# In-degrees of a four-layer graph network: taken early from comparisons of the edge tables' keys, instead of by column sums of the count matrix

## The chip, the cores and the metric

The kernel runs on one core of a Trainium2 chip. The metric is device time in microseconds (us), from several executions. A profile of one execution gives the timeline of each engine: TensorE (PE, matmuls), VectorE (DVE), ScalarE (ACT), GpSimd (POOL) and SyncE (SP, which issues most DMAs and waits for their semaphores).

## The reference

A graph of 3125 nodes with 256 features and 50000 edges, sorted by destination. Each of four layers takes for every node the mean of its sources' features over its in-degree:

```python
def _sage_conv(x, src, dst, Wl, Wr, b):
    n = x.shape[0]
    agg = jax.ops.segment_sum(x[src], dst, num_segments=n)
    deg = jax.ops.segment_sum(jnp.ones_like(dst, dtype=x.dtype), dst, num_segments=n)
    mean = agg / jnp.maximum(deg, 1.0)[:, None]
    return mean @ Wl + x @ Wr + b
...
    h = jax.nn.relu(_sage_conv(x, src, dst, Wl1, Wr1, b1))
    h = jax.nn.relu(_sage_conv(h, src, dst, Wl2, Wr2, b2))
    h = jax.nn.relu(_sage_conv(h, src, dst, Wl3, Wr3, b3))
    return _sage_conv(h, src, dst, Wl4, Wr4, b4)
...
h = jnp.maximum(_layernorm(x, axis=-1), 0.0)
x = x + _L0_gnn_ref(h, edge_index, ...)
```

The widths of the layers are 256, 256, 128, 256 and 256.

## The kernel before

**The product.** The scatter-add is a matrix product. A count matrix `counts` (source node by destination node, fp16, 25 tiles of 128 sources) is built on the chip, and each layer multiplies the features, split into a high and a low fp16 part (`H`), by it. Destinations are cut into seven chunks of 512 nodes; chunk 6 is the tail of 53. A layer works through the chunks in the order 5, 6, 4, 3, 2, 1, 0 (`ORDER`); I call the work on one chunk a round, 0 to 6.

**Filling the count matrix.** A chunk's columns are made from its edges in windows of destinations. For each step of a window VectorE makes one-hots of sources and keys (lines 1438 and 1445, by comparison with constants), TensorE multiplies them into a PSUM bank (line 2072), and ScalarE copies the bank into `counts` (line 1794). The first chunk is made before round 0 (32 pairs of windows, `FILLS[-1]`; the banks are used in turn, in pairs of `window_ps` and `agg_ps`); the others are made inside layer 1, woven between the matmuls of the product (line 2241). The function `script` spreads them over a round's 25 tiles, and every engine's program walks the same script, so that the written order of each engine is fixed: dictionaries such as `between`, `first_round` and `second_round` say behind which window or tile (k) of a round a further piece of work stands.

**The rest of layer 1.** Round q scales its sum by the reciprocal in-degrees of its 512 nodes (`scale_agg`, line 1536, from the tile `rdeg`, a row that is the same on all partitions), multiplies by the weights (`lin_part`, 2135; `narrow_part`, 2184), and splits, turns and stores the new features one round later (`relu`, `high_part`, `low_part` at line 1557, SyncE's transposes). Inside the fill and round 0 TensorE also ranks the edges (line 1950), selects the table rows (`select_edges`, 1989), turns layer 1's input (`h0_turn`, 2017) and multiplies it by its own weights (2029, copied by ScalarE at 1775).

**The in-degrees.** They are made in two ways. For rounds 0 to 2, `add_degrees` (line 2263) multiplies the finished columns of `counts` by ones, 2 columns to a matmul, 25 tiles for each 128 nodes; VectorE clamps and inverts them (`degrees`, 1582 and 1584), TensorE turns them into a row (`turn_degrees`, 2291), and ScalarE copies it to `rdeg` (1818). For rounds 3 to 6, `cut_steps` (line 1510) compares every edge's key with the node numbers of its window and one more, so that the difference of two neighbouring columns, summed over the edges by TensorE (`sum_cuts`, line 2279), is the degree. VectorE brings the sum to `rdeg` with the maximum of 1 (`take_degrees`, 1518); SyncE stores the row to DRAM (845), loads it as columns (847), VectorE inverts 128 x 4 (`invert_degrees`, 1523), SyncE stores the columns (850) and loads them as a row on all partitions (853), all in `turn_degree_row` of the round. SyncE's issues stand in one order, so each waits for those ahead; `double_tail` (822) copies the tail rows of `counts` that a round's last tile needs. Windows with very many edges would be made in another way (`heavy_windows`); with this input none are.

## Time and profile before

| | us |
|---|---|
| median of 3 runs | 664.43 |
| lowest, highest | 664.3, 667.71 |
| span of the profiled execution | 659.6 |
| TensorE busy in it | 622.7 (94%) |
| VectorE busy | 276.2 (42%) |
| ScalarE busy | 179.1 (27%) |

The stages by the trace, in us from the start of the span: loads and edge tables to 15; the first fill 15 to 50; round 0 from 54, round 1 from 106, round 2 from 130, round 3 from 165, round 4 from 202, round 5 from 240, round 6 from 278; layers 2 to 4 from about 312 to the end. A row of a timeline gives the start, the time from the first instruction's start to the last one's end, engine, line, operation, output<-input with shapes and the number of instructions in the group; in square brackets stands the idle time of the engine ahead of it and what ended it. Matmuls overlap each other by a part of their time, so the start of the next row tells more than the length. A granted clock of 1.00 is TensorE's full clock.

### The profile page before, as it was taken

To read this page: it belongs to the slowest core of one execution; us is meant where nothing else is said; L and a number is where in the kernel's file an instruction comes from. 1 tells how busy PE (TensorE), PEld (TensorE's weight loads), DVE (VectorE), ACT (ScalarE), POOL (GpSimd) and SP (SyncE) were. 2 spreads that over 40 slices of the span, in tenths; PEclk is the share of its full clock that TensorE was granted. 3 is DMA by queue.
4 is the path that set the end of the run, shared out by engine and by line. 5 is a ranking of instruction groups with operands and counts; after the bars stand their busy time and mean duration, and the time that the engine had idled before them with its cause. 6 is when DMAs were issued, how large, how long until landed. Compare 5 with 4: busy or idle time off the path is not lost.

```text
span 659.6 us, 10093 instructions
## 1 busy us (share of the span) xinstructions
PE 622.7 (94%) x4071; PEld 345.0 (52%) x4072; DVE 276.2 (42%) x526; ACT 179.1 (27%) x381; POOL 42.8 (6%) x91
## 2 busy tenths in 40 slices
PE   5679998899999899998999999899999999999998
PEld 4436555555554455553444444444445555646686
DVE  6978877678788779711212121111120100101011
ACT  3886854265643623210111011121110000000000
POOL 8002300000000000000000000000001011010110
PEclk9977999999999999999999999999999999999999
DMA  8301200510231122242534431445430223032030
GB/s 265 95 0 49 79 1 2 183 51 6 69 33 52 34 52 65 50 136 48 160 87 117 122 85 45 101 111 144 120 121 1 54 70 112 0 112 83 30 113 33
DMA packets 63526, 50.98 MB, mean 77 GB/s; under 512 B 35510, under 2 KB 48347, under 8 KB 63480
## 3 DMA queue, kind: packets, MB, share of 16 engines
q1 hardware_dynamic: 63124, 49.74, 26.6%
q8 instruction: 32, 0.52, 0.3%
q0 software_dynamic: 240, 0.37, 0.2%
q10 hardware_dynamic: 116, 0.24, 0.1%
q14 instruction: 14, 0.11, 0.1%
HBM read 28.15 MB, written 16.60 MB: 68 GB/s over the span
## 4 chain that ended last, share of the span: by engine, by line
PE 78%; DMA 7%; DVE 7%; ACT 3%; issue 2%; SPq 1%; POOL 1%; DVEq 0%; ACTq 0%; POOLq 0%
PE agg_ps L2241 27%; PE window_ps L2241 18%; PE lin_ps L2159 6%; PE lin_ps L2176 5%; PE window_ps L2072 4%; PE lin_ps L2135 3%; DMA rdeg_d<-newH 3%; PE lin_ps L2029 2%; PE window_ps L2217 2%; PE agg_ps L2217 2%; DMA rdeg_d<-rdeg 2%; DVE early L1445 1%; PE lin_ps L2263 1%; ACT counts L1794 1%; PE lin_ps L2184 1%
## 5 line engine op out<-in xcount | busy, mean ns | idle before, releaser
L2241 PE MATMUL agg_ps<-counts,H 128*128 128x512 f16 (+3 forms) x1026 | 235.0, 355 | 1.6 <-DVE aggT L1536 1.5
L2241 PEld LDWEIGHTS agg_ps<-counts,H 128*128 128x128 f16 (+1 forms) x1026 | 79.2, 98 | 56.6 <-issue 10.8
L1794 ACT ACTIVATE counts<-window_ps 128x400 f16<-128x400 f32 x150 | 73.6, 507 | 64.5 <-PE window_ps L2072 50.6
L1438 DVE TENSOR_TENSOR counts<-early 128x2048 f16<-128x2048 bf16 x66 | 77.9, 1215 | 6.3 <-PE window_ps L2072 4.8
L2241 PE MATMUL window_ps<-counts,early 128*128 128x512 f16 (+2 forms) x346 | 77.6, 379 | 0.0
L2241 PEld LDWEIGHTS window_ps<-counts,early 128*128 128x128 f16 (+1 forms) x346 | 33.7, 98 | 41.5 <-issue 3.4
L2241 PE MATMUL window_ps<-counts,H 128*128 128x512 f16 (+2 forms) x291 | 55.3, 346 | 0.0
L1536 DVE SCALAR_TENSOR_TENSOR aggT<-agg_ps,columns,rdeg 128x512 f32<-128x512 f32 (+1 forms) x27 | 16.9, 659 | 81.2 <-PE agg_ps L2241 62.6
L2072 PEld LDWEIGHTS window_ps<-counts 128*128 128x128 f16 x412 | 30.8, 99 | 34.3 <-issue 4.6
L1438 DVE TENSOR_TENSOR early<-early 128x1024 f16<-128x1024 bf16 (+1 forms) x69 | 43.8, 684 | 7.4 <-PE window_ps L2072 5.9
L2241 PE MATMUL agg_ps<-counts,early 128*128 (+4 forms) x297 | 46.5, 314 | 0.0
L2072 PE MATMUL window_ps<-counts 128*128 128x100 f16 x412 | 41.4, 210 | 2.0 <-DVE counts L1438 1.8
L2241 PEld LDWEIGHTS window_ps<-counts,H 128*128 128x128 f16 x291 | 24.9, 97 | 29.2 <-issue 1.5
L2072 PE MATMUL window_ps<-early 128*128 128x100 f16 (+1 forms) x256 | 33.2, 227 | 7.3 <-DVE early L1445 5.3
L1100 POOL TENSOR_TENSOR newH<-newH,plan 128x256 f32<-128x256 f32 (+1 forms) x25 | 17.4, 726 | 347.0 <-DMA newH<-in_x_dram 347.0
L2072 PEld LDWEIGHTS window_ps<-early 128*128 128x128 f16 x256 | 21.6, 101 | 34.0 <-ACT counts L1794 6.9
L1840 ACT ACTIVATE newT<-newT,columns 128x512 f32<-128x512 f32 (+1 forms) x21 | 13.4, 663 | 92.3 <-DVE newT L1672 65.8
L1536 DVE SCALAR_TENSOR_TENSOR aggT<-window_ps,columns,rdeg 128x512 f32<-128x512 f32 (+1 forms) x13 | 9.0, 712 | 67.2 <-PE window_ps L2241 64.3
L1557 DVE SCALAR_TENSOR_TENSOR partsT<-newT,columns,partsT 128x512 f16<-128x512 f32 (+1 forms) x16 | 10.6, 662 | 58.4 <-ACT partsT L1854 58.3
L2241 PEld LDWEIGHTS agg_ps<-counts,early 128*128 128x128 f16 (+1 forms) x297 | 22.1, 97 | 24.3 <-issue 1.1
L1658 DVE TENSOR_TENSOR newT<-lin_ps,newH 128x512 f32<-128x512 f32 (+1 forms) x11 | 7.3, 666 | 51.0 <-PE lin_ps L2159 51.0
L2135 PE MATMUL lin_ps<-aggT,W 128*128 128x512 f32 (+1 forms) x56 | 25.1, 564 | 3.0 <-DVE aggT L1536 3.0
(241 smaller groups left out, 631.9 us busy)
## 6 DMA issues: line engine op xcount, KB each, us to landing
selfT<-hT_d SPq DMA_DIRECT2D x18, 512.0 KB, 4.2
hT_d<-newT SPq DMA_DIRECT2D x12, 512.0 KB, 4.5
rdeg<-rdeg_d SPq DMA_DIRECT2D x22, 256.0 KB, 4.1
counts<-in_x_dram SPq DMA_DIRECT2D x6, 512.0 KB, 7.9
hT_d<-counts SPq DMA_DIRECT2D x6, 512.0 KB, 3.4
newH<-in_x_dram SPq DMA_DIRECT2D x6, 512.0 KB
out_dram<-newT SPq DMA_DIRECT2D x5, 512.0 KB
hT_d<-newT SPq DMA_DIRECT2D x6, 256.0 KB, 3.9
```

The lines of the kernel that those rows point to most:

```text
L1100: nc.gpsimd.tensor_tensor(x4[0:q, i, :], x4[0:q, i, :], b4rows[0:q, :], ALU.add).then_inc(x4_biased, 1)
L1438: v.tensor_tensor(hots_of(group).rearrange("p r a (n d) -> p r a n d", d=2), pairs.unsqueeze(1).unsqueeze(1).broadcast_to([P, n, 2, P // 2 ...
L1536: v.scalar_tensor_tensor(out=aggT[:, h, 0:n], in0=(agg_ps, window_ps)[bank][:, h, 0:n], scalar=unscale[:, l - 1:l], in1=rdeg[:, 0:n], op0= ...
L1794: a.activation(counts[:, :, 2 * w * WIN:2 * (w + 1) * WIN].rearrange("p t (a w) -> p a t w", a=2), window_bank(FILL_AT[w])[:, 0:2 * KEYS]. ...
L1840: a.activation(newT[:, h, 0:n], source, ACT.Relu, bias=bT[:, bias + h:bias + h + 1]).then_inc(relu_done[l], 1)
L2029: last = m(h0_ps(j)[h][:, 0:n], W14[:, 1, k, h * P:(h + 1) * P], x_T[c][:, k, 0:n], start=(k == 0), stop=(k == 1))
L2072: m(window_bank(at)[:, key0:key0 + keys], one_src, one_key, start=(j == 0), stop=(j == STEPS[w] - 1)).then_inc(hot_used, 1)
L2135: last = m(lin_ps[:, h, 0:n], W14[:, 0, k, h * P:(h + 1) * P], aggT[:, k, 0:n], start=(k == 0), stop=(k == 1))
L2159: last = m(lin_ps[0:rows_, g, i * D:(i + 1) * D], h, w, start=(j == 0), stop=(j == len(ops) - 1))
L2176: last = m(lin_ps[:, h, 0:n], w, r, start=(i == 0), stop=(i == len(ops) - 1))
L2217: last = m((agg_ps, window_ps)[bank][:, h, cols], tile[:, part, h * P:(h + 1) * P], counts[0:rows_, k, c * CH + g * HALF_CH:c * CH + (g + ...
L2241: last = m((agg_ps, window_ps)[bank][:, h, 0:n], tile[:, part, h * P:(h + 1) * P], counts[0:rows_, k, chunk_cols(c, n)], start=first and p ...
```

## The change

All in-degrees are now made from comparisons, by `cut_steps`, `sum_cuts` and the trip through DRAM. `add_degrees`, `degrees`, `turn_degrees`, `copy_degrees` and GpSimd's clearing of `rdeg` are gone. The comparisons stand in rows of `counts` that are not in use yet. Chunk 5's sums are made in the first fill, those of chunks 4 and 6 at the start of round 0, and those of chunks 3 to 0 are compared in round 1 and summed in round 2. ScalarE, not VectorE, takes each sum out of PSUM as one row of one partition; the clamp to 1 is part of `invert_degrees`. The last four chunks share one load and one store of columns (128 x 16). `rdeg` has further columns for the tail chunk, and each round's row is loaded when the round before has been scaled. The ranking of the low edges, one set of own products and the plan of the heavy windows move behind the whole first fill, and the bank in which the ranks stand changes.

```diff
-            first_round = {0: lambda: (h0_moments(3), bases_late(2)), 1: lambda: (degrees(0), h0_low_part(2)),
+            first_round = {0: lambda: (cut_steps(1), cut_steps(2), h0_moments(3), bases_late(2)), 1: lambda: h0_low_part(2),
...
-                           12: lambda: h0_low_part(4), 13: lambda: h0_shift(5), 15: lambda: h0_low_part(5),
+                           12: lambda: (invert_degrees(1), h0_low_part(4)), 13: lambda: h0_shift(5), 15: lambda: h0_low_part(5),
...
-                            20: lambda: copy_turned(1, 0, 0)}
+                            16: lambda: (cut_steps(3), cut_steps(4)), 20: lambda: copy_turned(1, 0, 0),
+                            21: lambda: (cut_steps(5), cut_steps(6))}
...
+            def take_degrees(i):
+
+                c = CUT_ORDER[i]
+                part, row_ = degree_row(c)
+                if i == 3:
+                    act.wait_ge(rows_kept, 16 * 2 * SPAN)
+                act.wait_ge(cuts_summed, i + 1)
+                bank = lin_ps[:, 0, :] if i == 2 else degree_ps
+                a.activation(row_, bank[part, 0:size_of(c)[0]], ACT.Copy).then_inc(degrees_taken, 1)
...
             def select_edges():
 
+                pe.wait_ge(degrees_taken, 1)
                 pe.wait_ge(lo_made, 2)
...
                     if l == 1 and not last:
+                        if q == 2:
+                            sp.wait_ge(rdeg_columns_stored, 16 * 4)
+                        if q != 1:
+                            load_place_rdeg(2 if q == 0 else q + 1)
                         double_tail(q + 1)
...
+                        if l == 1 and q == 1:
+                            for i in range(3, NCH):
+                                store_degree_row(i)
+                            sp.wait_ge(degree_row_stored, 16 * NCH)
+                            load_degree_columns(list(range(NCH - 3)))
                         if by_dma(q):
                             move_turned(q)
                         if l == 1 and not last:
                             store_H(q)
+                        if l == 1 and q == 1:
+                            sp.wait_ge(degree_inverted, 3)
+                            store_rdeg_columns(list(range(NCH - 3)))
...
-            between = {4: lambda: select_edges(), 12: lambda: h0_turn(0), 18: lambda: own_products(0),
-                       27: lambda: h0_turn(1), 28: lambda: (rank_low(), own_products(1))}
-            first_round = {3: lambda: turn_bases(), 4: lambda: h0_turn(2), 7: lambda: own_products(2),
+            between = {2: lambda: sum_cuts(0), 4: lambda: select_edges(), 12: lambda: h0_turn(0), 18: lambda: own_products(0),
+                       27: lambda: h0_turn(1)}
+            first_round = {1: lambda: (sum_cuts(1), sum_cuts(2)), 3: lambda: turn_bases(), 4: lambda: h0_turn(2), 7: lambda: own_products(2),
...
                 pe.wait_ge(window_stored, filled_after(q - 1))
-                if q < BY_STEPS:
-                    add_degrees(q)
-                else:
-                    if q < NCH - 1:
-                        sum_cuts(q)
+                if q == 1:
+                    pe.wait_ge(own_copied, 2 * IN_LIN)
+                elif q > 1:
                     pe.wait_ge(low_done[1], q - 1)
...
+                    if q == 2 and k in LATE_SUM_K:
+                        sum_cuts(3 + LATE_SUM_K.index(k))
```

`LATE_SUM_K` is (2, 6, 10, 14), ScalarE's copies stand one tile later each, and the late inversion at tile 23 of round 2.

**In the first fill**, TensorE's order around window 4. Before: the first four windows, the selection of the edge rows, the next windows.

```order
L2072 MATMUL agg_ps<-early 128x200 [waits hot_made]
L2072 MATMUL agg_ps<-early 128x200
L1989 MATMUL degree_ps<-ident,counts 128x98 [waits consts_made,lo_made]
L1989 MATMUL degree_ps<-ident,counts 128x98 x3
L1989 MATMUL turn_ps<-ident,counts 128x98 x4
L2072 MATMUL window_ps<-early 128x200 [waits window_stored]
L2072 MATMUL window_ps<-early 128x200 [waits hot_made]
```

The same place now, on TensorE; line 2337 is `sum_cuts`, 2068 the selection, 2151 the windows' steps.

```order
L2337 MATMUL degree_ps<-counts,newH 128x512 [waits lo_made,cuts_made]
L2337 MATMUL degree_ps<-counts,minus_one 128x512
L2151 MATMUL agg_ps<-early 128x200 x2
L2151 MATMUL agg_ps<-early 128x200 [waits hot_made]
L2151 MATMUL agg_ps<-early 128x200
L2068 MATMUL degree_ps<-ident,counts 128x98 [waits consts_made,lo_made,degrees_taken]
L2068 MATMUL degree_ps<-ident,counts 128x98 x3
L2068 MATMUL turn_ps<-ident,counts 128x98 x4
L2151 MATMUL window_ps<-early 128x200 [waits window_stored]
L2151 MATMUL window_ps<-early 128x200 [waits hot_made]
```

The sums stand between the second and the third window, and the selection, which writes the same bank, has one more wait, for `degrees_taken`. ScalarE's order there now, where line 1868 is the copy of a window and 1895 the taking of the sums:

```order
L1832 ACTIVATE H<-counts 128x4x256 [waits h0_made_first]
L1868 ACTIVATE counts<-window_ps 128x2x25x8 [waits hot_used]
L1868 ACTIVATE counts<-agg_ps 128x2x25x8 [waits hot_used] x2
L1895 ACTIVATE counts<-degree_ps 1x512 [waits cuts_summed]
L1868 ACTIVATE counts<-window_ps 128x2x25x8 [waits hot_used] x2
L1868 ACTIVATE counts<-agg_ps 128x2x25x8 [waits hot_used]
```

The taking stands behind the copies of windows 0 to 3, and so the selection does too.

**Between rounds 1 and 2**, VectorE before: the low part of round 0's features, two steps of one-hots, the scaling of round 1's sum, the degrees of round 2.

```order
L1557 SCALAR_TENSOR_TENSOR partsT<-lin_ps,columns,partsT 128x512 [waits high_done_1]
L1120 TENSOR_LOAD heavy [waits plan_made]
L1438 TENSOR_TENSOR counts<-early 128x8x256 [waits h0T_stored_3,h0T_stored_4,h0T_stored_2,h0T_stored_5,h0T_stored_1,h0T_stored_6,h0T_stored_0,hot_used,step_sources,step_tables]
L1438 TENSOR_TENSOR counts<-early 128x8x256 [waits hot_used]
L1536 SCALAR_TENSOR_TENSOR aggT<-agg_ps,columns,rdeg 128x53 [waits agg_done_1,lin_done_1,rdeg_made]
L1536 SCALAR_TENSOR_TENSOR aggT<-agg_ps,columns,rdeg 128x53 [waits agg_done_1]
L1582 TENSOR_SCALAR newH<-lin_ps 128x4 [waits degree_done]
L1584 RECIPROCAL newH<-newH 128x4 [waits dve_order]
```

VectorE now:

```order
L1645 SCALAR_TENSOR_TENSOR partsT<-lin_ps,columns,partsT 128x512 [waits high_done_1]
L1596 TENSOR_TENSOR counts<-early,cut_at 128x640 [waits cuts_summed,lo_made,step_tables]
L1596 TENSOR_TENSOR counts<-early,cut_at 128x640
L1596 TENSOR_TENSOR counts<-early,cut_at 128x750
L1596 TENSOR_TENSOR counts<-early,cut_at 128x935
L1596 TENSOR_TENSOR counts<-early,cut_at 128x80
L1596 TENSOR_TENSOR counts<-early,cut_at 128x40
L1596 TENSOR_TENSOR counts<-early,cut_at 128x240 x2
L1194 TENSOR_LOAD heavy [waits plan_made]
L1514 TENSOR_TENSOR counts<-early 128x8x256 [waits h0T_stored_3,h0T_stored_4,h0T_stored_2,h0T_stored_5,h0T_stored_1,h0T_stored_6,h0T_stored_0,hot_used,step_sources,step_tables]
L1514 TENSOR_TENSOR counts<-early 128x8x256 [waits hot_used]
L1624 SCALAR_TENSOR_TENSOR aggT<-agg_ps,columns,rdeg 128x53 [waits agg_done_1,lin_done_1,rdeg_tail_loaded]
L1624 SCALAR_TENSOR_TENSOR aggT<-agg_ps,columns,rdeg 128x53 [waits agg_done_1]
```

All comparisons for the last four chunks stand ahead of the one-hots and of the scaling. TensorE at the same place, before:

```order
L2241 MATMUL agg_ps<-counts,H 128x53 [waits tail_doubled] x2
L1120 TENSOR_LOAD heavy [waits plan_made]
L2263 MATMUL lin_ps<-newH,counts 128x2 [waits low_done_1,window_stored,step_tables]
L2263 MATMUL lin_ps<-newH,counts 128x2 x99
L2241 MATMUL agg_ps<-counts,H 128x512 [waits agg_scaled_1]
L2241 MATMUL agg_ps<-counts,H 128x512
L2072 MATMUL window_ps<-counts 128x100 [waits hot_made,window_stored]
```

and now:

```order
L2313 MATMUL agg_ps<-counts,H 128x53 [waits tail_doubled] x2
L1194 TENSOR_LOAD heavy [waits plan_made]
L2313 MATMUL agg_ps<-counts,H 128x512 [waits low_done_1,agg_scaled_1,window_stored,step_tables]
L2313 MATMUL agg_ps<-counts,H 128x512
L2151 MATMUL window_ps<-counts 128x100 [waits hot_made,window_stored]
```

The 100 matmuls with 2 columns are gone, and the first product of round 2 follows on the last one of round 1.

**SyncE in round 2 and at the start of round 3**, now: 868 stores a row of sums, 881 loads the columns, 885 stores them inverted, 896 loads a round's row, 854 is `double_tail`, 848 loads layer 1's input and 910 stores new features.

```order
L910 DMA hT_d<-newT 256x1x53 [waits relu_done_1]
L868 DMA rdeg_d<-counts 1x512 [waits degrees_taken] x4
L881 DMA newH<-rdeg_d 128x16x1 [waits degree_row_stored]
L917 DMA H_d<-newH 128x256 [waits turn_moved_1,turn_copied_1]
L885 DMA rdeg_d<-newH 128x16x1 [waits degree_inverted]
L896 DMA rdeg<-rdeg_d 128x512 [waits rdeg_kept,agg_scaled_1,rdeg_columns_stored]
L854 DMA counts<-counts 53x512 [waits chunk_begun]
L848 DMA selfT<-hT_d 128x2x512 [waits own_added]
L910 DMA hT_d<-newT 256x1x512 [waits relu_done_1]
```

Before, the four rows of columns were stored and loaded in rounds 3 to 6, one in each; now one load and one store of 128x16 stand in round 2, and the row of round 3 and its `double_tail` stand behind the store's landing.

## Rows read from the trace of the kernel before

**Rows 1.** TensorE's timeline, rounds 3 to 6: start, us, instruction, [idle before <- releaser].

```profile
183.47 0.34 PE L2072 MATMUL turn_ps<-counts 128*128 128x100 f16 x4 [0.73 <-DVE counts L1438]
...
221.54 0.26 PE L2072 MATMUL window_ps<-counts 128*128 128x100 f16 x2 [1.47 <-DVE counts L1438]
...
251.69 0.31 PE L2072 MATMUL window_ps<-early 128*128 128x100 f16 x3 [0.92 <-DVE early L1438]
...
311.90 2.38 PE L2135 MATMUL lin_ps<-aggT,W 128*128 128x512 f32 x5 [2.97 <-DVE aggT L1536]
```

**Rows 2.** TensorE's timeline in the first fill, around window 4.

```profile
17.59 0.86 PE L1989 MATMUL degree_ps<-ident,counts 98*128 98x98 f16 x4
...
18.82 0.61 PE L2072 MATMUL window_ps<-early 128*128 128x200 f16 x2
```

**Rows 3.** ScalarE's timeline: a copy of windows in the fill, and a 128x512 copy.

```profile
19.89 0.89 ACT L1794 ACTIVATE counts<-agg_ps 128x400 f16<-128x400 f32 x2
...
103.57 0.60 ACT L1818 ACTIVATE rdeg<-degree_ps 128x512 f32<-128x512 f32 x1 [0.41 <-PE degree_ps L2291]
```

**Rows 4.** VectorE's timeline in the fill, at the group before which window 4 stands.

```profile
19.30 0.74 DVE L1445 TENSOR_TENSOR early<-early 128x384 f16<-128x384 bf16 x2 [0.78 <-PE window_ps L2072]
```

**Rows 5.** TensorE's timeline, end of the first fill and start of round 0.

```profile
40.35 5.71 PE L1950 MATMUL degree_ps<-counts,newH 98*128 98x512 f16 x16 [0.68 <-DVE counts L1208]
...
50.03 3.34 PE L2263 MATMUL lin_ps<-newH,counts 128*128 128x2 f16 x100 [1.98 <-ACT counts L1794]
...
54.12 0.71 PE L2072 MATMUL window_ps<-early 128*128 128x200 f16 x3
```

**Rows 6.** ScalarE's timeline, end of the first fill.

```profile
46.94 0.32 ACT L1775 ACTIVATE counts<-lin_ps 128x53 f32<-128x53 f32 x2 [2.22 <-PE lin_ps L2029]
```

**Rows 7.** TensorE's timeline, end of round 0 and start of round 1.

```profile
102.45 1.08 PE L2291 MATMUL degree_ps<-newH 128*128 128x128 f32 x8
...
105.98 0.93 PE L2263 MATMUL lin_ps<-newH,counts 128*53 128x2 f16 x25 [1.67 <-issue]
...
107.42 1.09 PE L2017 MATMUL window_ps<-newH,counts 128*128 128x128 f32 x8 [0.30 <-DVE newH L1584]
```

**Rows 8.** TensorE's timeline, start of round 2.

```profile
126.44 3.22 PE L2263 MATMUL lin_ps<-newH,counts 128*128 128x2 f16 x100
```

**Rows 9.** VectorE's timeline, start of round 2.

```profile
125.55 0.75 DVE L1557 SCALAR_TENSOR_TENSOR partsT<-lin_ps,columns,partsT 128x512 f16<-128x512 f32 x1 [4.67 <-ACT partsT L1854]
126.44 2.36 DVE L1438 TENSOR_TENSOR counts<-early 128x2048 f16<-128x2048 bf16 x2
```

**Rows 10.** Line 1510, VectorE's comparisons for the late cuts, by form: ns min/median/max.

```profile
L1510 DVE TENSOR_TENSOR partsT<-early,cut_at x5: 239/824/1125, 160.4 to 279.7; 128x640 f16<-128x640 bf16 x2, 128x750 f16<-128x750 bf16 x1, 128x935 f16<-128x935 bf16 x1, 128x80 f16<-128x80 bf16 x1
L1510 DVE TENSOR_TENSOR newH<-early,cut_at x3: 193/401/402, 279.9 to 280.3; 128x240 f16<-128x240 bf16 x2, 128x40 f16<-128x40 bf16 x1
```

**Rows 11.** TensorE's timeline, the starts of rounds 3 and 6.

```profile
162.73 1.46 PE L2241 MATMUL agg_ps<-counts,H 128*128 128x512 f16 x6
...
165.01 0.59 PE L2241 MATMUL agg_ps<-counts,H 128*128 128x512 f16 x2
...
278.27 0.96 PE L2241 MATMUL agg_ps<-counts,H 128*128 128x512 f16 x3 [0.82 <-DVE aggT L1536]
```

**Rows 12.** VectorE's timeline, a reciprocal of round 4 and the last scaling of layer 1.

```profile
220.19 0.18 DVE L1523 RECIPROCAL newH<-newH 128x4 f32<-128x4 f32 x1 [3.68 <-DMA newH<-rdeg_d]
...
310.34 1.41 DVE L1536 SCALAR_TENSOR_TENSOR aggT<-agg_ps,columns,rdeg 128x512 f32<-128x512 f32 x2 [12.56 <-DMA rdeg<-rdeg_d]
```

**Rows 13.** SyncE's timeline, the column store of round 3.

```profile
182.25 0.38 SPq L850 DMA_DIRECT2D rdeg_d<-newH  x1
```

**Rows 14.** SyncE's waits in the whole span: us in total, times, longest.

```profile
SPq L853 <- DMA rdeg_d<-newH: 36.0, 4, 9.7
```

**Rows 15.** Stretch after that store: length, busy us of each engine (instructions), PEclk, DMA share.

```profile
183.00:183.50 0.50, 0.03 (x1) 0.06 (x2) 0.50 (x2) 0.00 (x0) 0.00 (x0) 1.00 0.49 4
```

**Rows 16.** The same view at the start of round 0.

```profile
55.00:60.00 5.00, 5.00 (x29) 2.50 (x28) 3.58 (x16) 3.67 (x12) 0.00 (x0) 0.67 0.39 130
```

355 lines of the change are left out of this document (179 added, 176 removed).

## The prediction

> **What bounds the kernel now.** I read the views from the whole to the places that the change touches: first the busy shares (the table of the profile section: TensorE has work in nearly all of the span, VectorE and ScalarE in less than half), then TensorE's timeline of layer 1 for its waits, then VectorE's, ScalarE's and SyncE's timelines at those waits. All of the change lies in layer 1, before about 315 us; layers 2 to 4 keep their instructions, so their half of the span is taken as it is. In layer 1 TensorE sets the pace except at four kinds of place: the first fill (15 to 50 us), where a chain TensorE → ScalarE → VectorE → TensorE turns through four PSUM banks; the seams between rounds; one wait per late round that VectorE hands on while it waits for the reciprocal's trip through DRAM; and the end of layer 1. The reader should see in [rows 1] what there is to win in rounds 3 to 6: 0.73, 1.47, 0.92 and 2.97 us. So an edit counts if it changes TensorE's own work, or what is late at a seam. The profiled span is 659.6 us and the median run 664.43, 4.8 more; I make the sum against the span and add 4.8.
>
> **The fill (+3.5 us).** Before, TensorE ran the selection of the edge rows at 17.59, and window 4 began 1.23 us later, at 18.82 [rows 2]. Now the selection shares its bank with the first cut sums and waits until ScalarE has taken them. ScalarE does that only behind its copies of windows 0 to 3, which end at 19.89 + 0.89 = 20.78; a copy of one row of 512 is bounded by the 128x512 copy, 0.60 [rows 3], and I take that, since width and not partitions sets its time. So 21.4 for the selection and 22.6 for window 4, 3.8 us later than 18.82. VectorE gave 0.78 at 19.30 waiting for that very window [rows 4], so its chain moves by the whole: +3.8, and its one new piece of comparisons and the inversion add 0.4 beside it. At the other end of the fill the old order was window copies, then own products and the low ranks (TensorE 40.35, 5.71 us), the 100 degree matmuls (50.03, 3.34), and round 0's first windows at 54.12 [rows 5]; ScalarE had been idle for 2.22 us at 46.94, that is from 44.72 [rows 6]. Now the low ranks and own products stand behind the whole fill and the degree matmuls are gone. ScalarE's part ends at about 44.7 + 3.8 + 2.2 for five window copies (0.89 for two [rows 3]) = 50.7; then TensorE's own products, put at 1.0 for 8 matmuls of fp32, the ranks at 3.5 (full clock) to 5.71, taken 4.3, ScalarE's copy of the rank rows, as long as the 128x512 copy, and VectorE's bases with the first group, taken as the group of [rows 4], 0.74, and a quarter more: 57.5 instead of 54.12. That is +3.4, call it +3.5. Bounds: +1.5 if ScalarE catches up in the idle 2.22 us, +5 if the clock is low in the ranks.
>
> **Round 0 (+0.3).** Turning the degrees is removed: 1.08 us of TensorE, 0.92 to the next matmul [rows 7]. Added are two sums of 1136 columns; six matmuls of 512 columns take 1.46, 0.24 each [rows 11], so 0.5. They and the next turn wait for two more ScalarE copies, 0 to 1, taken 0.6. The three comparison pieces of VectorE at the start of the round lie in its idle time there, up to 0.7 if not.
>
> **Seam of rounds 0 and 1 (−1.6).** The 25 degree matmuls go (0.93), as does the wait of 0.30 for the reciprocal, and the turns no longer wait for ScalarE's copy of the reciprocals: what started at 107.42 can start some 1.6 earlier [rows 7]. At least 0.9 is certain.
>
> **Seam of rounds 1 and 2 (+4.1).** This is the largest single term. Before, VectorE finished the low part at 125.55 + 0.75 = 126.30; TensorE used the time behind it for 100 degree matmuls, 126.44 to 129.66, while VectorE made two steps of one-hots (2.36) and then scaled the sum, so that nobody waited [rows 8, 9]. Now TensorE has nothing there, and VectorE runs all late comparisons between the low part and those steps: by [rows 10] two of 640 at 0.82, one of 750 (between 0.82 and 1.13; by width 0.94), 1.13 for 935, 0.24, 0.19 and two of 0.40, in sum 4.9. First matmul of round 2: 126.30 + 4.9 + 2.36 + 0.2 = 133.8 against 129.66, +4.1. The same pieces cost nothing earlier: VectorE had waited 4.67 for ScalarE ahead of the low part [rows 9], but the new order puts them behind it. Bounds +3.3 (back-to-back pieces overlap by a tenth each) and +5.5 (no cover, low clock after a gap of some 7 us).
>
> **Round 2 and the seams behind it (+0.7).** Turning the degrees goes (−0.92, as in [rows 7]). All late cut sums now stand in round 2: the many small matmuls of the last chunk and three lots of two to six that add up to 512 or 1024 columns, by 0.24 for 512 about 0.5 to 0.6 each. The small ones stood within TensorE's work of round 6, so they only move. The three others stood at the seams, and there they were free: round 3 begins 0.82 us after the six matmuls that end round 2, at 165.01, with the sums in between, and the seam of round 6, which has none, shows the same 0.82 as an open wait for the scaled sum [rows 11]. Within round 2 they have no cover: 3 × 0.55 = +1.65. Bounds 0 and +1.9.
>
> **Rounds 3 to 5 (−3.2).** VectorE waited for the columns load (3.68 at 220.19 [rows 12]) and handed 1.47 to TensorE, and 0.73 in the round before; in round 5 it is 0.92 [rows 1]. With all reciprocals made early these go; some window wait of a tenth or two stays, and small waits behind them (0.3 in all) go too: −3.2, bounds −1.5 and −4.
>
> **Round 6 (−2.3).** TensorE was done at about 308.1 and VectorE scaled at 310.34, behind the load of the reciprocals [rows 12]; so 2.97 [rows 1] falls to what the scaling itself takes: −2.3, bounds −1.3 and −2.97.
>
> **The column store (0).** SyncE now issues one load and one store of 2048 single numbers instead of four of 512, and between the store and its landing it can issue nothing that stands behind. A store of 512 was issued at 182.25 [rows 13], and SyncE waited 36.0 us for four of them, up to 9.7 each [rows 14]; but the DMA engines were busy with it for half a microsecond at most, a share of 0.49 in 183.00 to 183.50 [rows 15]. So I take a fixed latency with little per number, about 11 us for 2048; the other end is four times the wait, 36 to 39. The store goes out near 170 on the new clock (the end of round 2, moved by what stands above), and the tail copy for round 3's last tile, which queues behind it, is wanted about 34 us behind that round's first matmul (165.01 [rows 11]; a round takes 36 to 38, as the two waits at 183.47 and 221.54 in [rows 1] stand apart), at 199 + 10 = 209; I give it and the load ahead of it 5 us. A store of up to 34 us costs nothing.
>
> The Trainium skill, "DMA: Bandwidth & Descriptors", section Rules for kernel authors, says that a strided or non-contiguous last dimension is lowered to one descriptor for each element, and its Specifications say that below 512 B the DMA engine does read-modify-write. That speaks for the long end: by it the store's time goes with its elements, and the sum would be some 5 us larger. The burst of half a microsecond in the trace speaks against a time that the engines spend on descriptors, though not against a slow way to memory behind them.
>
> **Sum.** 3.5 + 0.3 − 1.6 + 4.1 + 0.7 − 3.2 − 2.3 = +1.5. Span 661.1, time 661.1 + 4.8 = **665.9**.
>
> **The rivals.**
> 1. *The store is slow* (chance 0.15). If 2048 numbers take 38.6 us, SyncE issues the tail copy at 170 + 38.6 = 208.6, and TensorE waits for it some 4 to 6 us in the last tile of round 3: 665.9 + 5 = 671. It decides from 34 us on. For it: the wait of 9.7 for 2 KB [rows 14]. Against it: the short burst [rows 15].
> 2. *The fill gives its delay back* (0.24). ScalarE has idle time at the fill's end [rows 6], and TensorE's granted clock in 55 to 60 was 0.67 [rows 16], between its two levels of 1.2 and 2.4 GHz; dense ranks right ahead of round 0 may bring the full clock earlier. Then the fill costs 0 and round 0 begins faster: 665.9 − 3.5 − 1 = 661.4, down to 659 if the seam of round 2 costs only 3.3 as well. Against it: the wait of VectorE for the very window that is put off.
> 3. *TensorE's removed work is all that counts* (0.06): 7.5 us of degree matmuls and 2.4 of turns go, the seams are refilled by window steps, and the late waits go too: 664.4 − 9.9 + 1 ≈ 655. Against it: at the seam of rounds 1 and 2 TensorE can't go on without the scaled sum.
> 4. *Low clock behind the new gaps* (0.11): after the gap at the second seam and the new one in the fill TensorE runs at half clock for some further microseconds: a pair of 512-column matmuls takes 0.59 [rows 11] at the full clock, and some five pairs at half the clock cost about 2.5 us: 668.5. Slower than before, from a gap that the old kernel filled with degree matmuls.
> 5. *The late waits stay* (0.04): if VectorE's wait in rounds 3 to 5 had another cause than the trip through DRAM, 3 of the 5.5 us are not won: 669.
>
> **How the numbers follow.** The sum as forecast has 0.40, 662.5 to 668.5 by its bounds. A measurement of this kernel can tell about 0.5% from no change, 661.1 to 667.8. Faster than that: 0.06 from rival 3, 0.11 from rival 2, 0.05 from the lower edge: 0.22. Slower: 0.15 from rival 1, 0.09 from rivals 4, 0.04 from rival 5, 0.05 from the upper edge: 0.33. Between: 0.45. The range, 658.5 to 671.5, leaves out rival 3 and the outer ends of rivals 1 and 2.
>
> **What would show it.** Right: window 4 of the fill begins at 22 to 23 us and round 0 at 57 to 58; TensorE idle for 6 to 7.5 us at the seam of rounds 1 and 2 with VectorE's comparisons inside it; no waits over 0.5 in rounds 3 to 5 at the places of [rows 1]; the last scaling of layer 1 right behind its sum; SyncE's wait behind the big store under 15 us and no wait of TensorE at round 3's last tile. Wrong: the selection starts right at 18 us, or ScalarE takes the sums earlier than its place in the order says; VectorE's comparisons cost under 3 us; the store takes over 34.

## The result

| | before | after |
|---|---|---|
| median, 20 runs each | 664.36 us | 667.74 us |
| lowest, highest | 659.65, 668.56 | 663.76, 669.13 |
| ratio after to before | | 1.0052, 95% interval 1.003 to 1.0073 |
| span of the profiled execution | 659.6 | 666.7 |
| span of a second profiled execution | 661.5 | 662.1 |

The changed kernel is slower by 3.4 us at the median, a small loss that is just clear of its noise; 665.9 was forecast, in a range of 658.5 to 671.5. The two kernels were traced twice each, because traces of one kernel already stand up to 4.6 us apart; a difference of two single traces (7.1 us for the first pair) says less than the medians. An execution's time is its span plus 1.8 us (668.48 against 666.7 for the first trace of the changed kernel), not plus 4.8: the first traced execution of the kernel before was one of the short ones.

The page of the changed kernel, its busy times and the chain that ended last (shares of the span by engine, then by line):

```profile
PE 620.0 (93%) x3836; PEld 340.4 (51%) x3837; DVE 276.5 (41%) x524; ACT 181.2 (27%) x385; POOL 38.8 (6%) x87
PE 84%; DVE 5%; ACT 5%; issue 2%; POOL 1%; DMA 1%; SPq 1%; DVEq 0%; ACTq 0%; POOLq 0%
```

TensorE is busy for 2.7 us less than before (622.7) in a span that is longer: what was saved in work came back as waiting. The table follows the stages through both pairs of traces, by the start of the first matmul of each.

| start of | before, first and second trace | after, first and second trace | means, after less before | what the sum had by then |
|---|---|---|---|---|
| round 0, first windows | 54.12, 54.91 | 61.51, 59.78 | +6.1 | +3.5 |
| round 1, products | 106.85, 108.09 | 114.81, 112.71 | +6.3 | +2.2 |
| round 2, products | 129.60, 133.71 | 142.31, 138.54 | +8.8 | +6.3 |
| round 3, products | 165.01, 167.46 | 182.92, 178.34 | +14.4 | +7.0, and the last chunk's sums, 3.2 |
| weights behind round 6 | 311.90, 313.73 | 319.67, 315.09 | +4.6 | +1.5 |
| end of span | 659.6, 661.5 | 666.7, 662.1 | +3.9 | +1.5 |

The last chunk's sums are some hundred small matmuls. The forecast gave them no size, since they only move from round 6 to round 2; TensorE took 3.2 us for them in either place (285.31 to 288.48 before, 166.07 to 169.25 now).

**The fill.** TensorE around window 4, the place of [rows 2], where the columns are start, us, instruction, and the wait ahead with what ended it:

```profile
16.99 0.63 PE L2337 MATMUL degree_ps<-counts,newH 128*128 128x512 f16 x1
...
22.01 0.83 PE L2068 MATMUL degree_ps<-ident,counts 98*128 98x98 f16 x4 [3.29 <-ACT counts L1895]
...
23.22 0.95 PE L2151 MATMUL window_ps<-early 128*128 128x200 f16 x4
```

ScalarE at the same place, as [rows 3], and VectorE, as [rows 4]:

```profile
20.62 0.89 ACT L1868 ACTIVATE counts<-agg_ps 128x400 f16<-128x400 f32 x2
21.39 0.57 ACT L1895 ACTIVATE counts<-degree_ps 1x512 f32<-1x512 f32 x1
```

```profile
23.70 0.74 DVE L1521 TENSOR_TENSOR early<-early 128x384 f16<-128x384 bf16 x2 [4.45 <-PE window_ps L2151]
```

The selection waits 3.29 us for the taking of the sums at 21.39 (line 1895), which stands behind the window copies. Window 4 begins at 23.22 instead of 18.82, and VectorE's next group at 23.70 instead of 19.30: 4.4 later, both. The copies and the moments (the sums by which layer 1's input is normalised) stand in the same order behind it, so the delay runs on.

The end of the fill, as [rows 5], TensorE, with VectorE beside it:

```profile
51.02 0.51 PE L2151 MATMUL agg_ps<-early 128*128 128x200 f16 x2 [1.99 <-ACT counts L1868]
51.33 1.84 PE L2108 MATMUL lin_ps<-counts,W 128*128 128x53 f32 x8
52.96 6.07 PE L2027 MATMUL turn_ps<-counts,newH 98*128 98x512 f16 x16
...
61.51 0.66 PE L2151 MATMUL window_ps<-early 128*128 128x200 f16 x3 [2.05 <-DVE early L1521]
```

```profile
53.30 1.01 DVE L1596 TENSOR_TENSOR counts<-early,cut_at 128x440 f16<-128x440 bf16 x3 [2.09 <-issue]
...
59.79 0.80 DVE L1290 TENSOR_TENSOR counts<-counts 98x128 f16<-98x128 f16 x5 [3.75 <-ACT counts L1948]
```

Before, the ranks (5.71 us at 40.35) ran beside ScalarE's moments and VectorE's plan. Now they stand alone: VectorE waits for them, ScalarE waits 5.55 us for them, and behind them come a row copy, the bases and a first group before a window can start.

The seam of rounds 0 and 1, as [rows 7]: the 25 small matmuls are gone, and TensorE waits for the scaled sum.

```profile
114.81 0.26 PE L2313 MATMUL agg_ps<-counts,H 128*128 128x53 f16 x4 [1.76 <-DVE aggT L1624]
```

**The seam of rounds 1 and 2**, as [rows 8, 9]: VectorE, then TensorE.

```profile
134.71 0.75 DVE L1645 SCALAR_TENSOR_TENSOR partsT<-lin_ps,columns,partsT 128x512 f16<-128x512 f32 x1 [4.81 <-ACT partsT L1929]
135.37 4.34 DVE L1596 TENSOR_TENSOR counts<-early,cut_at 128x640 f16<-128x640 bf16 x8
139.63 2.35 DVE L1514 TENSOR_TENSOR counts<-early 128x2048 f16<-128x2048 bf16 x2
141.90 0.44 DVE L1624 SCALAR_TENSOR_TENSOR aggT<-agg_ps,columns,rdeg 128x53 f32<-128x53 f32 x2
```

```profile
142.31 1.01 PE L2313 MATMUL agg_ps<-counts,H 128*128 128x512 f16 x2 [7.32 <-DVE aggT L1624]
```

Eight comparisons, 4.34 us, stand between the low part and the one-hots. TensorE waits 7.32 us; before it had its 100 small matmuls there, and waited for nothing.

**Rounds 3 to 6.** None of the waits of [rows 1] is left: TensorE's only waits over 0.7 us from round 3 to the end of layer 1 are the 0.82 at the seams, and the last is

```profile
319.67 1.10 PE L2207 MATMUL lin_ps<-aggT,W 128*128 128x512 f32 x2 [0.61 <-DVE aggT L1624]
```

```profile
318.12 1.41 DVE L1624 SCALAR_TENSOR_TENSOR aggT<-agg_ps,columns,rdeg 128x512 f32<-128x512 f32 x2 [10.50 <-PE agg_ps L2313]
```

The 2.97 of [rows 1] is 0.61 and the last scaling is released by TensorE, no longer by a DMA as in [rows 12].

**The big column store**, SyncE's timeline, as [rows 13]:

```profile
178.88 0.39 SPq L885 DMA_DIRECT2D rdeg_d<-newH  x1
190.00 0.34 SPq L896 DMA_DIRECT2D rdeg<-rdeg_d  x1
190.38 0.70 SPq L854 DMA_DIRECT2D counts<-counts  x1
```

2048 numbers land 11.1 us after the issue, 512 took 9.7 (182.25 to 191.93, [rows 13, 14]). Over all traces the store of 2048 took 10.8 to 11.3 us, and the eight of 512 in the two traces of the kernel before took 8.3 to 10.5. The tail copy for round 3 goes out at 190.38 and is wanted at about 217.

### The profile page after: what moved, and what is told of

The parts are those of the page before. It is cut to its first block, busy times and chain, and to the rows that moved or that the text cites. A ratio compares the mean times of both kernels' runs of the same rounds, so it can differ in the third digit from the quotient of the medians.

```text
span 666.7 us, 9640 instructions
## 1 busy us (share of the span) xinstructions
PE 620.0 (93%) x3836; PEld 340.4 (51%) x3837; DVE 276.5 (41%) x524; ACT 181.2 (27%) x385; POOL 38.8 (6%) x87
## 4 chain that ended last, share of the span: by engine, by line
PE 84%; DVE 5%; ACT 5%; issue 2%; POOL 1%; DMA 1%; SPq 1%; DVEq 0%; ACTq 0%; POOLq 0%
PE agg_ps L2313 33%; PE window_ps L2313 18%; PE lin_ps L2231 5%; PE window_ps L2151 5%; PE lin_ps L2248 5%; PE lin_ps L2207 4%; PE lin_ps L2108 3%; PE lin_ps L2256 2%; PE window_ps L2289 2%; PE agg_ps L2289 2%; ACT counts L1868 2%; PE turn_ps L2151 1%; DVE aggT L1624 1%; PE turn_ps L2027 1%; PE degree_ps L2337 1%
## 5 line engine op out<-in xcount | busy, mean ns | idle before, releaser
L2313 PE MATMUL agg_ps<-counts,early 128*128 (+4 forms) x297 | 46.5, 314 | 0.0
L1917 ACT ACTIVATE newT<-lin_ps,columns 128x512 f32<-128x512 f32 (+1 forms) x14 | 8.9, 633 | 69.2 <-PE lin_ps L2248 69.2
```

The costliest lines, as they stand in the source:

```text
L1917: a.activation(newT[:, h, 0:n], source, ACT.Relu, bias=bT[:, bias + h:bias + h + 1]).then_inc(relu_done[l], 1)
L2313: last = m((agg_ps, window_ps)[bank][:, h, 0:n], tile[:, part, h * P:(h + 1) * P], counts[0:rows_, k, chunk_cols(c, n)], start=first and p ...
```

## The experiments

Eleven runs stand beside the first two: each kernel once more, for a second trace, and nine variants. "The changed kernel" is the one of the diff. The variants' medians are of 6 or 12 executions against the 667.74 of the changed kernel and the 664.4 of the kernel before; the intervals of single ratios are 0.3 to 0.4% wide to each side, so that a difference of two variants is known to some 2 us, and the traces say where it lies.

### Both kernels once more

> The kernel before, unchanged, profiled once more. Its runs lie between 658.4 and 668.2 us, and the first profile has a span of 659.6. If the spread lies in layer 1's clock phases or in the first stretch (loads before the fill), this trace differs from the first there and its span tells how far the comparison of two single traces can be trusted: a difference of up to 4 us between two traces of one kernel is expected; the stages behind 15 us should agree within 1 us each.

> The changed kernel once more, for a second trace. Its first two thirds of layer 1 should repeat: round 0's first windows at 61 to 62.5 us, the seam's wait 7.3, the span between 662 and 667.3 by its runs; only the stretches where the granted clock is under 1.00 should move, by up to 1 us each.

Spans 661.5 and 662.1. The first 32 us repeat within 0.1 us; what moves later is TensorE's own work, and nearly all of it lies where its granted clock is under 1.00. The same stretches in the traces, first the kernel before (first trace, then second), then the changed one (first, second). A row gives the length, the busy us of TensorE, its weight loads, VectorE, ScalarE and GpSimd with their instructions, then the granted clock, the DMA share and GB/s:

```profile
110.00:115.00 5.00, 5.00 (x19) 2.28 (x18) 4.57 (x13) 1.26 (x4) 0.00 (x0) 1.00 0.00 0
130.00:135.00 5.00, 5.00 (x36) 3.14 (x34) 2.41 (x3) 2.51 (x5) 0.00 (x0) 0.66 0.24 76
```

```profile
110.00:115.00 5.00, 5.00 (x22) 3.67 (x21) 3.41 (x11) 2.46 (x6) 0.00 (x0) 0.54 0.00 0
130.00:135.00 5.00, 4.85 (x122) 4.14 (x122) 4.29 (x8) 0.61 (x2) 0.00 (x0) 1.00 0.41 56
```

```profile
115.00:120.00 5.00, 5.00 (x29) 3.77 (x27) 3.81 (x12) 2.36 (x6) 0.00 (x0) 0.66 0.24 54
```

```profile
115.00:120.00 5.00, 5.00 (x18) 2.28 (x18) 4.42 (x13) 1.29 (x5) 0.00 (x0) 1.00 0.00 0
```

In the first trace of the kernel before the clock is low at 130 to 135, in the second at 110 to 115; in the changed kernel 115 to 120 is at 0.66 in one and at 1.00 in the other. For the second trace of the changed kernel shifts of up to 1 us for each stretch were expected: the fill moved by 1.7, and round 1 (from its first product to round 2's, 27.5 and 25.8 us, with the same wait of 7.32 in both) by another 1.7, more than that. Of the fill's 1.7, 1.3 arise in one place, eight own products, first trace and second:

```profile
34.89 4.89 PE L2108 MATMUL lin_ps<-counts,W 128*128 128x512 f32 x8
34.70 3.62 PE L2108 MATMUL lin_ps<-counts,W 128*128 128x512 f32 x8
```

Single ones take 1.11 us in the first trace and 0.59 to 0.62 in the second, which looks like the low clock, but the clock column reads 1.00 there in both, so that this place stays open. The rest of the 4.6 us between two executions of one kernel lies where the low clock falls.

### The comparisons ahead of the low part

```diff
-                   15: lambda: low_part(1, 0, 0),
-                   16: lambda: (cut_steps(3), cut_steps(4)), 20: lambda: copy_turned(1, 0, 0),
-                   21: lambda: (cut_steps(5), cut_steps(6))}
+                   14: lambda: (cut_steps(3), cut_steps(4), cut_steps(5), cut_steps(6)),
+                   15: lambda: low_part(1, 0, 0), 20: lambda: copy_turned(1, 0, 0)}
```

> The changed kernel with one move: VectorE's comparisons for the last four chunks stand ahead of the low part of round 0's features (in round 1) and no longer behind it. Theory (VectorE's order sets the seam of rounds 1 and 2): they take the place of VectorE's wait of 4.8 us for ScalarE, their 4.3 us leave the seam, TensorE's wait there falls from 7.3 to about 3.0 to 3.8 us and the time by 3.5 to 4.5, to about 663.7 from 667.7. Rival (the comparisons delay the low part, since they don't fit ahead of it): the wait moves, and less than 1 us is won. Rival (the granted clock behind the gap is the price, and a gap of 3.5 us costs as much of it as one of 7.3): the seam gives 3.5 back and round 2 nothing; if the clock comes with the gap's length, round 2 gives 1 more.

Median 662.47 us, 5.3 less; ratio to the kernel before 0.9976 (0.9948 to 1.0003). VectorE and TensorE at the seam:

```profile
129.62 4.35 DVE L1596 TENSOR_TENSOR counts<-early,cut_at 128x640 f16<-128x640 bf16 x8
134.50 0.75 DVE L1645 SCALAR_TENSOR_TENSOR partsT<-lin_ps,columns,partsT 128x512 f16<-128x512 f32 x1 [0.53 <-ACT partsT L1928]
```

```profile
138.46 0.59 PE L2312 MATMUL agg_ps<-counts,H 128*128 128x512 f16 x2 [3.66 <-DVE aggT L1624]
```

The eight comparisons (4.35 us) take the place of VectorE's wait, 0.53 of which is left; the low part is not late; TensorE waits 3.66 instead of 7.32. The trace gives 3.9 at round 2's start and 4.3 at round 3's, so round 2 itself is 0.5 shorter behind the smaller gap, half of what the second rival allows for. The order of eight VectorE instructions is worth the whole loss of the change.

### The ranks back inside the fill

```diff
+  between (TensorE):  28: lambda: (rank_low(), own_products(1))
+  between (VectorE):  28: lambda: (below(2), below(3)), 30: lambda: plan_high()
+  between (ScalarE):  26: lambda: (h0_moment(4, 3), h0_high_part(2), own_copy(1))
-            own_products(1)
-            rank_low()
...
-            below(2)
-            below(3)
-            plan_high()
```

> The changed kernel with one piece put back: the low ranks (TensorE), the comparisons and the plan that belong to them (VectorE) and the own products of chunk 6 stand inside the first fill again, before its windows 28 to 31, as in the kernel before. Theory (the ranks were hidden behind ScalarE's moments and VectorE's plan in the fill, and behind it they stand alone): the first windows of round 0 begin at 57.5 to 58.5 instead of 61.5, and the time falls by 3 to 4 us, to 664. Rival (the chain of window copies on ScalarE sets the end of the fill, and the ranks inside it delay the windows by as much): under 1 us is won. Rival (the low granted clock costs it, not the order): the ranks take 6 us in either place and the start moves by less than 2.

Median 664.46 us, 3.3 less; ratio to the kernel before 1.0013 (0.9984 to 1.0042). TensorE:

```profile
45.00 6.29 PE L2025 MATMUL turn_ps<-counts,newH 98*128 98x512 f16 x16 [1.68 <-DVE counts L1282]
51.13 0.99 PE L2106 MATMUL lin_ps<-counts,W 128*128 128x53 f32 x8
...
58.69 0.66 PE L2149 MATMUL window_ps<-early 128*128 128x200 f16 x3 [2.74 <-DVE early L1521]
```

The ranks take 6.29 us, as long as outside (the granted clock is 0.50 in 45 to 50 us); but there they are covered. Round 0's windows begin 2.8 us earlier, 0.4 of it from an earlier start of the whole fill. 3 to 4 was expected, and the windows lie 0.2 behind the expected 57.5 to 58.5.

### The selection four windows later

```diff
-            between = {2: lambda: sum_cuts(0), 4: lambda: select_edges(), 12: lambda: h0_turn(0), ...
+            between = {2: lambda: sum_cuts(0), 8: lambda: select_edges(), 12: lambda: h0_turn(0), ...
```

> The changed kernel with one move: TensorE's selection of the edge rows stands ahead of window 8 of the first fill and no longer ahead of window 4, so that nothing waits for ScalarE's taking of the first sums. Theory (the wait of 3.3 us for that taking shifts the whole fill): window 4 begins at 19.5 to 20 instead of 23.2, round 0 begins 3 to 4 us earlier and the time falls by 3 to 4, to 664. Rival (the fill has slack later on and gives the delay back): window 4 moves but round 0 by less than 1 us, and so the time.

Median 661.51 us, 6.2 less; ratio to the kernel before 0.9959 (0.9929 to 0.9988). TensorE, windows 4 (the two products at 18.52) and 5:

```profile
17.00 0.63 PE L2337 MATMUL degree_ps<-counts,newH 128*128 128x512 f16 x1
...
18.52 0.54 PE L2151 MATMUL window_ps<-early 128*128 128x200 f16 x2
20.79 0.52 PE L2151 MATMUL window_ps<-early 128*128 128x200 f16 x2 [1.73 <-ACT counts L1868]
```

```profile
57.33 0.66 PE L2151 MATMUL window_ps<-early 128*128 128x200 f16 x3 [2.05 <-DVE early L1521]
```

Window 4 begins at 18.52, earlier than expected, and before the 18.82 of [rows 2]; window 5 waits 1.73 for its bank. Round 0 begins 4.2 us earlier than in the changed kernel. Of the 4.7 us by which window 4 moved, 4.2 arrive at round 0: the fill has next to no slack. Of the 6.2 at the median the trace explains 4.2 (round 2 at 138.18 against 142.31); the rest lies within the interval.

### The late sums in the gap

```diff
+                    if q == 2:
+                        for i in range(3, NCH):
+                            sum_cuts(i)          # ahead of round 2's first product; takes likewise on ScalarE
                     pe.wait_ge(low_done[1], q - 1)
...
-                    if q == 2 and k in LATE_SUM_K:
-                        sum_cuts(3 + LATE_SUM_K.index(k))
```

> The changed kernel with one move: the sums of the last four chunks (TensorE) and their taking (ScalarE) stand in the gap between rounds 1 and 2, ahead of round 2's first product, and no longer within round 2. Theory (within round 2 they lie bare on TensorE, 5.2 us; in the gap TensorE waits 7.3 us for VectorE anyway): the gap is filled but for the last chunk's sums, which end about 1 to 2 us behind the scaling, and the time falls by 3.5 to 4.5 us, 5 with a warmer clock behind it, to 663.5. Rival (round 2 is bound by VectorE's one-hots, not by TensorE): less than 1.5 us is won or the sums in the gap cost more than they free.

Median 663.74 us, 4.0 less; ratio to the kernel before 1.0006 (0.9978 to 1.0034). From the weights of round 0 (131.90 and here 132.48) to round 3 (182.92 and here 179.02) TensorE takes 46.5 us instead of 51.0, 4.5 less. So most of the 5.2 us by which round 2 had grown (40.61 against 35.41 in the first traces) were the sums' own time on TensorE, not a wait for one-hots: TensorE is the bound there. Their price within the round had two parts in the forecast: the last chunk's, which moved from round 6, and the 1.65 that had been covered at the seams.

### Matmuls in the gap whose result nothing uses

```diff
                     pe.wait_ge(low_done[1], q - 1)
+                    if q == 2:
+                        for k in range(100):
+                            m(lin_ps[:, 0, 0:2], ones16[:, :], ones16[:, 0:2], start=(k == 0), stop=(k == 99))
```

> The changed kernel with 100 matmuls of 2 columns on TensorE (their result is used by nothing), between rounds 1 and 2, where the kernel before had its degree matmuls: they begin when the low part is done and take 3.2 us of the gap of 7.3 us. Theory (the granted clock of 0.50 in the 5 us behind the gap comes from TensorE's idling in it): the clock recovers 2 to 3 us earlier and the time falls by 0.8 to 1.5 us, to 666.5. Rival (matmuls of 2 columns do nothing for the clock, as the 0.66 behind them in the kernel before suggests): no change, 667.7 within 0.5.

```diff
+                    if q == 2:
+                        pe.wait_ge(own_copied, 2 * NCH)
+                        for k in range(28):
+                            m(degree_ps[:, 0:512], ones16[:, :], H_tiles(1, 0, 1)..., start=(k == 0), stop=(k == 27))
                     pe.wait_ge(low_done[1], q - 1)
```

> The changed kernel with 28 matmuls of 512 columns on TensorE (their result is used by nothing) in the gap of 7.3 us between rounds 1 and 2; at 0.24 us each they take 6.7 us and end before the scaled sum is there. Theory (TensorE's idling in the gap lowers its granted clock behind it; matmuls of 2 columns don't hold it, dense ones do): the clock stays at 1.00 in 140 to 150, round 2's first pairs take 0.59 and not 1.05, and the time falls by 1.2 to 1.8 us, to 666.2. Rival (the clock behind the gap has another cause): clock 0.5 to 0.6 all the same, no change.

Medians 667.18 and 667.27 us. The granted clock behind the seam (142.3 in the changed kernel, 143.1 with the small matmuls, 142.4 with the wide ones): nothing in the gap, matmuls of 2 columns, matmuls of 512.

```profile
140.00:145.00 5.00, 2.69 (x13) 1.39 (x14) 3.59 (x6) 0.62 (x2) 0.00 (x0) 0.50 0.15 56
```

```profile
140.00:145.00 5.00, 1.88 (x8) 0.92 (x9) 4.38 (x7) 0.39 (x1) 0.00 (x0) 0.59 0.18 60
```

```profile
140.00:145.00 5.00, 3.80 (x31) 1.92 (x30) 4.75 (x6) 1.53 (x4) 0.00 (x0) 1.00 0.15 56
```

Behind the matmuls of 2 columns the clock was low as behind nothing. That fits the rival, but doesn't prove it: they ended at 139.1, and TensorE then idled for another 3.99 us. With the 28 of 512, which left an idle time of 1.20, it stayed at 1.00, as the theory said. What that is worth is read from the first sum in round 2, which stands behind four pairs of products, in the changed kernel (from 142.31) and with the wide matmuls (from 142.36):

```profile
146.85 0.41 PE L2337 MATMUL degree_ps<-counts,newH 128*128 128x512 f16 x1
```

```profile
144.79 0.41 PE L2337 MATMUL degree_ps<-counts,newH 128*128 128x512 f16 x1
...
167.18 1.04 PE L2313 MATMUL agg_ps<-counts,H 128*128 128x512 f16 x2
```

4.54 us against 2.43: the low clock behind the gap costs 2.1. But the whole of round 2 is only 0.8 shorter (39.85 instead of 40.61), because 1.3 come back later: behind the last chunk's sums, 3.2 us of small matmuls without a pause, the clock falls in this run (0.72 in 165 to 170) and three pairs take 1.05 each, the first of them at 167.18. In both traces of the changed kernel the same pairs take 0.59 to 0.60. So holding the clock at one place moved where it fell, and the median shows nothing of it.

### All three moves together

> Three moves at once on the changed kernel (comparisons ahead of the low part; ranks back inside the fill; selection at window 8), and the first three of the four late sums in the gap of 3.7 us that is left between rounds 1 and 2, the last chunk's sum in round 2 as before. Theory (each of the losses stands on the path by itself, so they add): 667.7 less 5.3, 3.3 and 4.5 to 6.2, less 1.7 for the sums in the gap: 651.5 to 653.5, clearly faster than both kernels (ratio to the kernel before 0.981 to 0.984). Rival (the losses in the fill overlap: the ranks hide only because the windows wait for the selection): 2 to 3 us less is won, 655 to 657.

```diff
   (the three moves above; the sums of chunks 3, 2, 1 in the gap, that of chunk 0 behind tile 2 of round 2)
+                        for i in range(3, NCH - 1):
+                            sum_cuts(i)
```

> The same three moves, the late sums within round 2 as in the changed kernel, and at the end of round 1 VectorE scales that round's sum ahead of the two steps of one-hots for round 2. Theory (TensorE waits at that seam for the scaled sum only): its wait of 3.7 us falls to 1.3, and the first windows of round 2 then wait up to 1 us for their one-hots: 652 to 654. If the one-hots are what is needed, as late as the scaling, the gap only moves by a step: 654 to 656.

```diff
   (the three moves above, and on VectorE)
+                        if q == 1:
+                            scale_agg(1, q, 0)
                         if 0 < q < NCH - 1:
                             ahead(q + 1)
-                        scale_agg(1, q, 0)
+                        if q != 1:
+                            scale_agg(1, q, 0)
```

Medians 653.46 and 653.34 us, ratios to the kernel before 0.983 (0.9794 to 0.9866) and 0.9834 (0.9798 to 0.9871). Both fell into the range that was expected from adding the single gains. Those in the fill don't overlap, within what traces of one kernel differ by: round 0's windows begin at 55.90 and 53.59, 5.6 and 7.9 us before 61.51, where the two single moves gave 2.8 and 4.2. There is no run with the three moves alone, so what the fourth piece of each adds isn't known. At the seam of the second:

```profile
126.95 0.59 PE L2313 MATMUL agg_ps<-counts,H 128*128 128x512 f16 x2 [1.50 <-DVE aggT L1624]
...
128.26 0.34 PE L2151 MATMUL window_ps<-counts 128*128 128x100 f16 x4 [0.72 <-DVE counts L1514]
```

TensorE waits 1.50 for the scaled sum and 0.72 for the one-hots, 2.2 in place of 3.7. Early in-degrees by comparisons with these placements are some 11 us faster than the kernel before; placed as they were first, they cost 3.4. Whether the kernel before would win too from scaling ahead of the one-hots wasn't tried.

### The kernel before, with its inversion three tiles later

```diff
-        CUT_AHEAD_K, CUT_K, CUT_SUM_K, TAKE_K, INVERT_K = 22, 1, 4, 4, 10
+        CUT_AHEAD_K, CUT_K, CUT_SUM_K, TAKE_K, INVERT_K = 22, 1, 4, 4, 13
```

> The kernel before (not the changed one) with one number changed: in rounds 3 to 5 VectorE inverts the columns three tiles later (behind tile 13 of the round instead of tile 10), so that it makes one-hots while the columns are still on their way from DRAM. Theory (the late waits of TensorE, 0.73, 1.47 and 0.92 us, are VectorE's wait for the columns load handed on): all three fall under 0.2 and the time falls by 2 to 3 us, to 661.8; round 6 keeps its wait of 3 us or more. Rival (they come from somewhere else, such as the spacing of the one-hots, or the later inversion delays the store, the reload and the transposes behind it by as much): the waits stay or come back at the rounds' ends and less than 1 us is won.

Median 679.3 us, ratio 1.0217 (1.0159 to 1.0274): much slower, the rival, and far beyond its price. SyncE's timeline in round 3, VectorE's at its end and TensorE's:

```profile
190.81 0.38 SPq L850 DMA_DIRECT2D rdeg_d<-newH  x1
200.29 0.35 SPq L853 DMA_DIRECT2D rdeg<-rdeg_d  x1
200.75 3.81 SPq L879 DMA_TRANSPOSE newH<-partsT  x2
```

```profile
205.86 0.82 DVE L1510 TENSOR_TENSOR partsT<-early,cut_at 128x640 f16<-128x640 bf16 x1 [5.22 <-DMA newH<-partsT]
```

```profile
206.94 0.40 PE L2279 MATMUL degree_ps<-partsT,newH 128*128 128x512 f16 x1 [1.89 <-DVE partsT L1510]
...
209.76 1.01 PE L2241 MATMUL agg_ps<-counts,H 128*128 128x512 f16 x2 [2.18 <-DVE aggT L1536]
```

The wait of 0.73 in the middle of round 3 is gone, but the store goes out at 190.81 instead of 182.25, SyncE can issue nothing for 9.5 us behind it, the transposes of the new features stand behind that, and VectorE waits 5.22 for them at the end of the round (line 1510 writes what they read). TensorE waits 1.89 and 2.18 there, 4.30 at the end of round 4, and the 0.92 of round 5 is still there. From round 3's start to the weights behind round 6 this trace takes 159.5 us, and the two of the kernel before 146.9 and 146.3, most of the 15 at the median. So the late trips cost the kernel before what VectorE handed on in the round, and they left little room in SyncE's queue: VectorE waited 2.12 us for the same transposes, too little to hold TensorE up. The changed kernel has neither, with a single trip in round 2.

## Why the prediction was right, and where it was not

The direction and the range were right, and the mechanisms were those that set the time, with sizes off in both directions.

- **The fill, +3.5.** This is the term that was mis-sized most: the traces' means give +6.1. The first half of it held: 3.8 was worked out for window 4, 4.4 measured, and the selection alone is worth 4.2 at round 0. What failed is "57.5 instead of 54.12", the chain at the fill's end. Own products took 1.6, not 1.0. The ranks took 6.07 in the first trace and 5.79 in the second, not 4.3: I had the 5.71 of [rows 5] and took a value nearer to the full clock without a row for it; the granted clock was 0.50 in 50 to 55 us of both traces, and the row should have been taken as it stood. From the ranks' end to the first window it took 2.5 us (row copy, bases, first group), put at 1.5. ScalarE's window copies, put to end at 50.7, ended at 52.5 and 51.1; the 1.5 us between these two are the eight own products at 34.89 that were slow in the first trace only, so that this part is chance. The rival in which the fill gives its delay back is refuted by the later selection.
- **Round 0, +0.3, and the seam of rounds 0 and 1, −1.6.** Together −1.3 forecast, +0.2 by the means. Round 0 itself, from its first windows to the last ones ahead of the seam, took 51.2 and 50.9 us, before 49.9 and 50.3: +1.0. Its new sums, put at 0.5, took about 1 us (64.11 to 65.1), at a granted clock of 0.63 to 0.68. At the seam the 25 matmuls did go, and 114.81 is followed at once by the turns at 114.95, but the path was another one: TensorE now waits 1.76 for the scaled sum. From the last window to round 1's first product it takes 2.1 us, before 2.9, so 0.8 of the 1.6 came there. "The three comparison pieces of VectorE lie in its idle time there" held: they take 1.01 us at 53.30, and VectorE waits 3.75 us further on. With the ranks inside the fill it no longer holds: VectorE makes them at 54.34, straight in the chain that ends at 58.69.
- **The seam of rounds 1 and 2, +4.1.** From the low part's end to round 2's first product it is 142.31 − 135.46 = 6.85 us, before 3.30: +3.55 at the seam itself, in both traces of each. (By the table's means the whole of round 1 with its seam grew by 2.5 only, since the kernel before lost 3 us to a low clock in round 1 of its second trace, and the changed one 1.7 in its first.) The comparisons cost 4.34, not 4.9, since joined pieces overlap; this was named as the lower bound. Moving them ahead of the low part gave 3.9 in the trace. The same paragraph of the prediction said that they would cost nothing there; that holds.
- **Round 2, +0.7 beside the moved sums of 3.2.** Measured: +5.6 by the means, +5.2 in the first pair, 3.9 forecast. Two sums in front of a seam are free and inside a round are not: the sums in the gap gave 4.5 back. The 1.7 beyond the forecast have two parts. At the full clock the four pairs that open the round take 2.4 us; they took 4.54 and 3.73 in the changed kernel and 4.10 and 2.44 in the one before, so the low clock makes 0.9 by the means. With that taken off, the round takes 38.5 us in both traces of the changed kernel and 33.75 in both of the one before, +4.75, which is 0.85 above the forecast; 0.36 of it is a wait for ScalarE's window copy at 157.09, and some 0.5 stays open.
- **Rounds 3 to 5, −3.2, and round 6, −2.3 and the moved 3.2.** From round 3's start to the weights behind round 6 the means give −9.8 (146.6 before, 136.8 after), against −8.7 forecast. The waits of [rows 1] went, 0.92 too, and round 6's 2.97 fell to 0.61, which is the forecast −2.3.
- **The column store, 0.** 11.1 us measured, 11 taken, 34 the point from which it would have decided. The bound of four times the wait was far off, and with it rival 1. Of the rule in the Trainium skill ("DMA: Bandwidth & Descriptors", Rules for kernel authors: one descriptor for each element) these traces show an effect of 1 to 2 us for 1536 more elements (8.3 to 10.5 us against 10.8 to 11.3), and not a time that goes with them.
- **The rival with the low clock** had the right place and nearly the right price, 2.5: behind the second seam it costs 2.1 and 1.3 us in the two traces. What it left out is that the kernel before pays there too, 1.7 in its first trace and nothing in its second, so that 0.9 is the difference. It decides little between the kernels, and more in how traces of one kernel differ.
- **The 4.8 us around the span** were a fault of reading: 1.8 lie around it, and 3.0 were the difference between a short execution and the median. Against the table's means the terms missed by +2.6 (fill), +1.5 (round 0 and its seam), −1.6 (round 1 and its seam), +1.7 (round 2), −1.1 (rounds 3 to 6) and −0.7 behind them, in sum +2.4: part of the nearness of 665.9 to 667.74 is errors that cancelled.

## What to carry to other kernels

Work that is taken off the busiest engine saves nothing if a chain through another engine is late at that place: ask for each added instruction of the other engines what stands behind it in their order, above all between the last work of one stage and the first of the next. A piece that costs 4 us behind a short instruction that others wait for can cost nothing ahead of it. Before an edit is given up for a small loss, undo its placements one at a time: here three moves of some lines, with a fourth, turned +0.5% into −1.7%. Behind a wait for a DMA that costs a microsecond there may be a queue that is nearly full; here, putting the waiting instruction later made everything behind it late and cost 15 us. An experiment that changes the clock at one place has to be read over the whole round, because the clock may fall at another.
